# Tile FFN of a graph network: six lots of gathered weights in the ring in place of four, asked for three lots ahead

**Profiler page.** One profiled execution on the slowest core, in us unless ns is written; L12 is line 12 of the kernel. 1 busy time (PEld: TensorE's weight loads), 2 busy tenths in 40 slices (PEclk: granted clock), 3 DMA queues, 4 the chain that ended last, 5 costly groups with the idle time before them and its releaser, 6 DMA issues. The chain is left out here.

```text
span 2259.2 us, 25981 instructions
## 1 busy us (share of the span) xinstructions
PE 1613.4 (71%) x6760; PEld 844.2 (37%) x6800; DVE 1589.2 (70%) x2918; ACT 803.7 (36%) x3567; POOL 1197.8 (53%) x1109
## 2 busy tenths in 40 slices
PE   5897799679634999946789885595009999536562
PEld 2443244444333556524334353232004444234331
DVE  7968964877865212207299999978687999857775
ACT  5537844512200111101177777666000000235442
POOL 0087777860067677764167677753005555136652
PEclk9899999679856999978889999899557999768876
DMA  4000000000062467412388888877208999258884
GB/s 158 1 2 2 2 2 1 2 6 1 1 224 94 161 231 244 148 19 90 133 276 291 274 273 283 268 236 194 38 0 276 310 309 312 94 200 304 293 288 168
DMA packets 137745, 350.54 MB, mean 155 GB/s; under 512 B 33903, under 2 KB 34159, under 8 KB 137226
## 3 DMA queue, kind: packets, MB, share of 16 engines
q0 software_dynamic: 69504, 178.12, 26.2%
q1 hardware_dynamic: 68122, 171.04, 21.6%
HBM read 290.82 MB, written 58.25 MB: 155 GB/s over the span
## 5 line engine op out<-in xcount | busy, mean ns | idle before, releaser
L647 POOL DMA_INDIRECT edge_low<-final_low,l_low_at x264 | 304.0, 1152 | 185.4 <-DVE l_low_at L945 105.2
L1483 POOL DMA_INDIRECT score_left<-gat_left,k_src_i x272 | 308.7, 1135 | 137.2 <-issue 58.3
L466 POOL DMA_INDIRECT edge_final<-final_low,final_at_i x264 | 268.0, 1015 | 212.3 <-PEq L262 119.3
L1603 ACT ACTIVATE score_spare<-score_prod 128x65 f32<-128x65 f32 x1088 | 262.7, 243 | 66.1 <-DVE score_prod L1647 66.1
L1586 PE MATMUL score_z<-gats_nxr,score_hot 128*128 x790 | 200.2, 393 | 103.4 <-DVE score_prod L1643 94.1
L1797 POOL DMA_INDIRECT agg_left<-gat_left,k_src_i x136 | 135.5, 996 | 235.7 <-ACTq L1780 138.0
L1830 PE MATMUL agg_acc<-agg_wx,agg_to 128*128 128x512 f32 x544 | 236.5, 598 | 0.0
L1603 ACT ACTIVATION_READ_ACCUMULATOR score_spare<-score_prod 128x1 f32 x1088 | 203.4, 187 | 0.0
L1643 DVE TENSOR_TENSOR score_prod<-score_left,score_z 128x1024 f32<-128x1024 f32 x136 | 165.5, 1217 | 39.5 <-DMA score_left<-gat_left,k_src_i 21.5
L1810 DVE TENSOR_TENSOR agg_wx<-agg_left,gat_alpha 128x1024 f32<-128x1024 f32 x136 | 165.7, 1218 | 7.3 <-DMA agg_left<-gat_left,k_src_i 7.3
L1647 DVE TENSOR_TENSOR score_prod<-score_prod,gats_att 128x1024 f32<-128x1024 f32 x136 | 165.6, 1218 | 0.0
(11 more groups left out here) (594 smaller groups left out, 3128.6 us busy)
## 6 DMA issues: line engine op xcount, KB each, us to landing
gat_kept<-score_left SPq DMA_DIRECT2D x68, 520.0 KB, 4.6
agg_left<-gat_kept SPq DMA_DIRECT2D x68, 520.0 KB, 4.5
moew_w<-in_L_ffn_W SPq DMA_DIRECT2D x16, 2048.0 KB
sig_w<-in_tile_table SPq DMA_DIRECT2D x8, 2048.0 KB, 14.8
score_row<-edge_local SPq DMA_DIRECT2D x34, 256.0 KB, 5.1
tile_out<-tile_y SPq DMA_DIRECT2D x24, 256.0 KB, 5.4
score_left<-gat_left,k_src_i POOLq DMA_INDIRECT x272, 4.7
edge_low<-final_low,l_low_at POOLq DMA_INDIRECT x264, 2.1
```

The costliest lines, as they stand in the source:

```text
L466: pool.indirect_dma_start(out=self.table, out_offset=bass.IndirectOffsetOnAxis(ap=self.at_i[:, c:c + 1], axis=0), in_=self.low[:, c, :], i ...
L647: pool.indirect_dma_start(out=low_t, out_offset=bass.IndirectOffsetOnAxis(ap=low_at[:, c:c + 1], axis=0), in_=low[:, c, :], in_offset=None ...
L1483: pool.indirect_dma_start(out=left[:, n % RING, u, :], out_offset=None, in_=table, in_offset=bass.IndirectOffsetOnAxis(ap=k.src_i[:, LOT * ...
L1603: i = act.activation(spare[:, h, :], prod[:, n % PRODS, 1, h, :], ACT.Copy, accum_out=alpha[:, out(n, 1)][:, h:h + 1])
```

**Starting point.**

| | us |
|---|---|
| median of 3 runs | 2266.76 (2264.94 to 2268.07) |
| the profiled execution, its own time | 2261.18 |
| its span | 2259.2 |
| first and last weights request of the stage start at | 2005.2 and 2209.6 |
| VectorE busy, of the 25 us from 2120 | 16.81 |
| TensorE busy, same stretch | 14.89 |
| GpSimd busy, same stretch | 13.77 |
| ScalarE busy, same stretch | 13.56 |

**Computes.**

```python
# xf: 1024 x 512, normalised; T = 64 tiles, DH = 128, GRID = 16
tidx = best_c * TPC + local_best                    # one tile for each token
h = jnp.einsum('nd,nhd->nh', xf, Wd[tidx])
hn = jax.nn.sigmoid(h)
idx = jnp.clip((hn * GRID).astype(jnp.int32), 0, GRID - 1)
base = jnp.take_along_axis(spline_bases[tidx], idx[..., None], axis=-1)[..., 0]
slope = jnp.take_along_axis(spline_slopes[tidx], idx[..., None], axis=-1)[..., 0]
local_pos = hn * GRID - idx.astype(h.dtype)
hs = base + slope * local_pos
y = jnp.einsum('nh,ndh->nd', hs, Wu[tidx]) * scale[tidx][:, None]
return x + y.reshape(B, S, D)
```

**Change tried.** The ring gets six seats. Four are the tile stage's own buffer as before; the other two lie in two buffers of 16 KB a partition that hold dead data at this point (three blocks each), with the fourth block of each in a new small buffer. GpSimd asks for the weights of three lots before its loop and in the loop for those of lot n+3 rather than n+1. The requests for token rows keep their places in the loop, so they now follow the weights of the same lot. All 96 blocks are still loaded, each by its own request.

```diff
@@ -2411,14 +2411,20 @@
                 c.then(dve.tensor_copy(token_i[:, :], tokens[:, 0:NL]))
 
 
-def tile_ffn(nc, k, table, rows_t, y_t, weight_i, token_i, room):
+def tile_ffn(nc, k, table, rows_t, y_t, weight_i, token_i, room, spare):
 
 
     with ExitStack() as ctx:
         m = Mem(nc, ctx, "tile")
         R4 = 4
         BITS = 4
+        R6 = 6
         w = m.sb("w", [P, R4, LB, ROW])
+        more = m.sb("more", [P, 2, ROW])
+        flat = [z[:, :, :].rearrange("p t d -> p (t d)") for z in spare]
+        places = [[w[:, r, u, :] for u in range(LB)] for r in range(R4)] + [
+            [z[:, u * ROW:(u + 1) * ROW] for u in range(LB - 1)] + [more[:, j, :]] for j, z in enumerate(flat)]
+        seat = lambda n, u: places[n % R6][u]
         x = m.sb("x", [P, R4, D])
         xt = m.sb("xt", [P, 2, KD, P])
         hr = m.sb("hr", [P, 2, P])
@@ -2435,14 +2441,14 @@
         yb = [m.ps(f"yb{i}", [P, D]) for i in range(2)]
         rb = [m.ps(f"rb{i}", [P, D]) for i in range(2)]
         rowed, copied = m.sem("rowed"), m.sem("copied")
-        w_got = [m.sem(f"w_got{i}") for i in range(R4)]
+        w_got = [m.sem(f"w_got{i}") for i in range(R6)]
         x_got = [m.sem(f"x_got{i}") for i in range(R4)]
         stored = [m.sem(f"stored{i}") for i in range(2)]
         turned, laid, hidden, squashed, filled, splined, scaled, summed, brought, steps = (m.sem(q) for q in (
             "turned", "laid", "hidden", "squashed", "filled", "splined", "scaled", "summed", "brought", "steps"))
         blk = lambda u: slice(u * BT, (u + 1) * BT)
         HG = GRID // 2
-        side = lambda n, u, s: w[:, n % R4, u, W_BASE:W_BASE + 2 * GRID].rearrange("p (f g) -> p g f", f=2)[
+        side = lambda n, u, s: seat(n, u)[:, W_BASE:W_BASE + 2 * GRID].rearrange("p (f g) -> p g f", f=2)[
             :, s * HG:(s + 1) * HG, :].unsqueeze(3).broadcast_to([P, HG, 2, BT])
 
         with nc.Block() as block:
@@ -2455,19 +2461,21 @@
                                             in_offset=bass.IndirectOffsetOnAxis(ap=token_i[:, n:n + 1], axis=0)).then_inc(x_got[n % R4], 16)
 
                 def weights(n):
-                    if n >= R4:
-                        pool.wait_ge(summed, n - R4 + 1)
+                    if n >= R6:
+                        pool.wait_ge(summed, n - R6 + 1)
                     for u in range(LB):
-                        pool.indirect_dma_start(out=w[:, n % R4, u, :], out_offset=None, in_=table, in_offset=bass.IndirectOffsetOnAxis(
-                            ap=weight_i[:, LB * n + u:LB * n + u + 1], axis=0)).then_inc(w_got[n % R4], 16)
+                        pool.indirect_dma_start(out=seat(n, u), out_offset=None, in_=table, in_offset=bass.IndirectOffsetOnAxis(
+                            ap=weight_i[:, LB * n + u:LB * n + u + 1], axis=0)).then_inc(w_got[n % R6], 16)
                 tokens(0)
                 weights(0)
                 tokens(1)
+                for n in range(1, R6 - 3):
+                    weights(n)
                 for n in range(NL):
                     if n + 2 < NL:
                         tokens(n + 2)
-                    if n + 1 < NL:
-                        weights(n + 1)
+                    if n + R6 - 3 < NL:
+                        weights(n + R6 - 3)
 
             @block.tensor
             def _(pe):
@@ -2480,13 +2488,13 @@
                     i.then_inc(turned, 1)
 
                 def down(n):
-                    pe.wait_ge(w_got[n % R4], 16 * LB * (n // R4 + 1))
+                    pe.wait_ge(w_got[n % R6], 16 * LB * (n // R6 + 1))
                     pe.wait_ge(laid, n + 1)
                     if n >= 2:
                         pe.wait_ge(copied, n - 1)
                     for u in range(LB):
                         for c in range(KD):
-                            i = pe.matmul(rb[n % 2][blk(u), 0:P], xt[:, n % 2, c, blk(u)], w[:, n % R4, u, c * P:(c + 1) * P],
+                            i = pe.matmul(rb[n % 2][blk(u), 0:P], xt[:, n % 2, c, blk(u)], seat(n, u)[:, c * P:(c + 1) * P],
                                           start=(c == 0), stop=(c == KD - 1), tile_position=(0, u * BT))
                     i.then_inc(rowed, 1)
 
@@ -2501,7 +2509,7 @@
                     if n >= 2:
                         pe.wait_ge(brought, n - 1)
                     for u in range(LB):
-                        i = pe.matmul(yb[n % 2][blk(u), :], hs[:, n % 2, blk(u)], w[:, n % R4, u, W_UP:W_UP + D],
+                        i = pe.matmul(yb[n % 2][blk(u), :], hs[:, n % 2, blk(u)], seat(n, u)[:, W_UP:W_UP + D],
                                       start=True, stop=True, tile_position=(0, u * BT))
                     i.then_inc(summed, 1)
                 turn_in(0)
@@ -2553,7 +2561,7 @@
                         act.wait_ge(summed, n - 1)
                     for u in range(LB):
                         i = act.activation(hs[:, n % 2, blk(u)], spline[:, n % 2, blk(u)], ACT.Copy,
-                                           scale=w[:, n % R4, u, W_SCALE:W_SCALE + 1])
+                                           scale=seat(n, u)[:, W_SCALE:W_SCALE + 1])
                     i.then_inc(scaled, 1)
 
                 def bring(n):
@@ -2640,13 +2648,13 @@
                     sp.wait_ge(stored[b], 16 * (NL // 2))
 
 
-def layer1_ffn(nc, k, a, rest, xn, xt, rows_t, slot_i, weight_i, token_i, out):
+def layer1_ffn(nc, k, a, rest, x1, xn, xt, rows_t, slot_i, weight_i, token_i, out):
 
     with ExitStack() as ctx:
         m = Mem(nc, ctx, "ffn1")
         y_t = nc.dram_tensor("tile_out", (NL * P, D), F32).ap()
         table = a["tile_table"]
-        tile_ffn(nc, k, table, rows_t, y_t, weight_i, token_i, xt)
+        tile_ffn(nc, k, table, rows_t, y_t, weight_i, token_i, xt, (x1, xn))
         got, stored = [m.sem(f"got{i}") for i in range(NT)], m.sem("stored")
         summed = m.sem("summed")
         y = xn
@@ -2701,7 +2709,7 @@
         with part(nc):
             layer1_gnn(nc, k, a, total, keys_t, local_t, x, x1, xn, xt, final, tail)
         with part(nc):
-            layer1_ffn(nc, k, a, x, xn, xt, rows_t, slot_i, weight_i, token_i, out)
+            layer1_ffn(nc, k, a, x, x1, xn, xt, rows_t, slot_i, weight_i, token_i, out)
 
 
 def lay_out(name, v):

```

**Estimate beforehand.** The prediction took transfers to bound the last stage and 7.5 us a lot as its pace; 34 us won less 10 us for late token rows left 24 us, so 2243 us, between 2231 and 2256 us.

**Outcome.** Faster: a run takes 1.3% less time than it did.

The kernel with the change takes 2236.98 us (median of 4 runs, 2232.52 to 2240.70) against 2267.41 us before in the same comparison. The ratio is 0.9872 with a 95% interval of 0.9851 to 0.9892, so the change wins 30.4 us. The profiled execution took 2240.26 us, its span is 2238.4 us.

The account below looks back on a forecast made before the run.

Parts of the forecast that it names:

- Both waits go: Last stage, weight ring: GpSimd's 48.1 us wait for a seat and TensorE's 44.8 us wait for weights should nearly go.
- The gain in the middle: Last stage: 9.2 us a lot falls to 7.5 us, 1.7 us each over 20 lots, 34 us won.
- What binds next: Last stage after the change: transfers bind, 2.67 MB a lot at 366 GB/s, 7.3 us; GpSimd 6.8, VectorE 7.06 us.
- The clock: Loop feeding VectorE: at the lower clock the up product takes 1.93, not 1.06 us; some lots about a microsecond longer.
- The late token rows, at the start: Start of the last stage: token rows asked for behind their lot's weights hold it back by about 4 us.
- The late token rows, at the end: Drain of the last stage: VectorE has nearly one lot more to do after the last landing, about 6 us.

**Why the prediction was right, and where its terms were off.**

The main cause is the number of seats. Before, weights were asked for when an earlier lot's up product freed a seat, and landed 10.9 to 11.6 us after that release, while VectorE could take a lot every 7.06 us; only about one lot's time was there for it. In that kernel about every second lot came 10.0 to 12.7 us after the one ahead; with the change most come 7.06 to 7.21 us apart. With the two seats alone, and the requests in their old order, the kernel took 2230.24 us against 2267.24 us; with one seat more, asking two lots ahead, it took 2231.34 us; with the order of requests alone, on four seats, 2481.12 us.

- **Both waits go.** The forecast was that GpSimd's wait for a seat (48.1 us) and TensorE's wait for weights (44.8 us) nearly vanish. They fell to 4.4 us and to nothing.
- **The gain in the middle.** The forecast was 9.2 us a lot falling to 7.5 us over 20 lots, 34 us. Measured, 8.78 us fell to 7.18 us over 23 intervals, 36.8 us. The 9.2 us was meant for the 20 lots that wait for a seat, and 8.78 us is the mean with the first lots, which don't; the 7.5 us was too high by 0.3 us. Together this is 2.8 us more than forecast. That 7.5 us came so near is partly luck, as the next point says: the limit that was named (7.3 us) and the one that binds (7.06 us in a lot that waits for nothing) lie only 0.2 us a lot apart.
- **What binds next.** The forecast named the transfers, 7.3 us a lot at 366 GB/s, as the limit. This step was wrong. VectorE's loop binds: with a quarter of the weights left unloaded, and the transfer engines busy for only 0.79 of the time, the pace stayed at 7.29 us, and with 1.30 us of VectorE's work left out it fell to 6.47 us. The 366 GB/s were read from the stretch from 2010.5 to 2032.5 us, in which GpSimd was still issuing the first lots and no result was stored yet (the first store was issued at 2037.89 us), and were taken for a ceiling. The transfer engines' busy share there is 1.00 (the last number but one of the row below), yet the run with less VectorE work held 400 to 417 GB/s in most slices at a share of 0.99, so a share near 1 did not show the ceiling of the rate. The Trainium skill, "HBM Reference", section "Specifications (TRN2)", says that a core streaming alone gets well above its share of about 358 GB/s, some 425 GB/s, bounded by its DMA engines; the trace of that run agrees with being above the share, and its highest slice of 417 GB/s stays below that figure. What held the 366 GB/s is open; GpSimd's requests, 17 in those 22 us, took 20.9 us of them, with the 0.3 us between them. The limits lie close together in the kernel after: from its first to its last token request GpSimd takes 7.0 us a lot, just under VectorE's 7.18 us.

```profile
2010.50:2032.50 22.00, 10.83 (x110) 8.92 (x110) 9.63 (x26) 8.11 (x17) 15.76 (x17) 0.81 1.00 366
```

- **The clock.** The forecast was that lots at the lower clock take about a microsecond longer. Neighbouring lots were 8.09 us apart where the up product took 1.94 us and 7.17 us where it took 1.07 us. The mean granted clock rose from 0.82 (2030 to 2200 us) to 0.91 (2050 to 2200 us) of full speed; TensorE was busy for 0.60 and 0.65 of these stretches.
- **The late token rows, at the start.** The forecast took off 4 us. They cost 6.5 us: the first lot was done 34.3 us after the first request in place of 27.8 us. The tokens of the third lot stand behind two more lots of weights, TensorE turns them before the second lot's down product, and VectorE stalls in the middle of the first lot for the second, as the timeline of after shows:

```profile
2034.49 2.56 DVE L2618 COPY_PREDICATED x_xt<-tile_over,tile_w 128x512 f32<-128x512 int32 x4
...
2037.13 1.11 PE L2487 MATMUL tile_tb<-k_ident,tile_x 128*128 128x128 f32 x4 [6.25 <-DMA tile_x<-tile_rows,x_token_i]
...
2042.56 0.23 DVE L2604 TENSOR_SCALAR tile_over<-tile_hn 128x128 f32<-128x128 f32 x1 [5.51 <-ACT tile_hn L2549]
```

  With the old order on six seats the start took 27.2 us, so the order is what costs it. TensorE's waits for token rows grew from 13.5 to 21.6 us, nearly all of them before the first lot was done. The whole stage was 4.9 us shorter with the old order (201.6 us against 206.5 us).
- **The late token rows, at the end.** The forecast took off 6 us for the drain. It cost nothing: the end took 7.0 us against 7.1 us. This follows from the wrong limit. With VectorE setting the pace the transfers ran ahead of it: the last token request started at 2178.3 us, and the last lot's down product at 2194.12 us waited for no landing. The 2.8 us more in the middle and the 2.5 us more at the start nearly cancel, so these 6 us, taken off for nothing, are why the kernel is 6.0 us faster than the forecast of 2243 us.

**What to carry to other kernels.**

Size a ring of buffers by its round trip: the time from release to landing, divided by the time that the slowest engine needs for one lot, rounded up, is the number of lots that must be on their way beside those in work. Here 11 us over 7 us makes two beside three in work, so five seats (2231.34 us) do what six do (2236.98 us). And look at what else shares the request queue: a small load that is needed early must not be put behind big ones that are needed late, which held up the first lot by 6.5 us here and, with four seats, made the kernel slower than before (2481.12 us).

**What the runs showed of the hardware that was not expected.**

- The DMA engines' busy share does not tell the rate that they can reach. While the first lots were asked for, before the change, they were busy for 1.00 of the time at 366 GB/s (2010.5 to 2032.5 us). With the second level of VectorE's selection left out the stage's gathers and stores ran at 400 to 417 GB/s for over 100 us (2063 to 2173 us) on the one core, at a share of 0.99 (2050 to 2180 us).
- GpSimd's request takes longer when it begins while VectorE's widest predicated copy runs, and not when the copy begins after it. In the timeline of after, two requests that overlap the same copy:

```profile
2114.84 0.94 POOL L2467 DMA_INDIRECT tile_w<-in_tile_table,x_weight_i  x1 [0.38 <-PE tile_yb L2512]
...
2115.28 1.37 DVE L2623 COPY_PREDICATED x_xt<-tile_over,x_xt 128x1024 f32<-128x1024 int32 x1
...
2116.08 1.55 POOL L2467 DMA_INDIRECT tile_w<-in_tile_table,x_weight_i  x1 [0.30 <-issue]
```

  The first runs 0.50 us beside the copy and takes 0.94 us. In the whole stage, 18 requests that began up to one request's length ahead of this copy and ran into it took 0.94 to 0.96 us; 19 that began inside it took 1.02 to 1.84 us, half of them 1.37 us or more. With that copy left out, the mean request for weights fell from 1.07 to 1.00 us (96 requests, 103.1 and 96.0 us busy). The Trainium skill, "SBUF — State Buffer", section "Who interferes with whom", says that a VectorE instruction with two SBUF inputs contends with a GpSimd instruction that reads SBUF, as both go through one shared port. The trace is in keeping with that; no run here isolates it.
